# First stage of a GNN kernel: index tables loaded first, weight loads on two queues, and columns of two vectors picked out by VectorE

## The chip, the cores and the metric

The kernel runs on one core of a Trainium2 chip. The metric is the device time of one execution in microseconds, the median over runs. Engines are called PE (TensorE), DVE (VectorE), ACT (ScalarE), POOL (GpSimd) and SP (SyncE, which here only issues DMAs). A queue is the list of DMAs that one engine has issued; all queues are served by the core's 16 DMA engines.

## What is computed

Two graph layers over 50,000 nodes of 256 features and 12,500 edges: a two-step graph attention (GAT) with a layer norm ahead of it, and a GINE layer, with residuals and layer norms. Cut to what the first stage serves:

```python
h = (x - mu) / jnp.sqrt(var + LN_EPS) * ln_w + ln_b
h = jax.nn.elu(_gat_conv(h, edge_index, W1, att_src1, att_dst1, b1, H1, C1, True))
x = _layernorm(x + _gat_conv(h, edge_index, W2, att_src2, att_dst2, b2, 1, D, False))
msg = jax.nn.relu(x[src] + edge_attr)
z = x + jax.ops.segment_sum(msg, dst, num_segments=N)
h = jax.nn.relu(z @ mW1 + mb1) @ mW2 + mb2
x = _layernorm(x + _layernorm_affine(x + jax.nn.relu(h), gamma, beta))
```

The attention softmax and the sums run over edges grouped by `dst`, which is sorted.

## The kernel before

The program is a row of stages, each closed by a barrier of all engines: `prepare`, `dense` (all nodes, in tiles of 512 rows), the softmax and messages of the two attention steps, and `gine` over the edges. Only `prepare` is touched.

`prepare` does three things. It loads `src` and `dst` as tables of 98 rows of 128 edges (`rows`, four of them: `src`, `dst`, `dst` one edge on, `dst` one edge back), from which VectorE makes flags and index columns, with four transposes on PE. It loads all weights. And it folds the layer norm's gain and bias into the weights: `ln_w` scales the rows of `W1` (`w1n`, whose first row is taken off the others), and `ln_b` times `W1` on PE gives a bias.

The weights are stored shifted by one row: `w1n[:, 0, :]` holds rows 1 to 128 of `W1`, `w1n[0:127, 1, :]` rows 129 to 255, and the last row is filled later with a computed bias (`z_bias`). `mw1n` is the same for the second layer. `lnwn` is `ln_w` in the same shifted order, one number to a partition, `lnb` is `ln_b`, one number to a partition and half, and `lnw0` is `ln_w[0]` on all partitions.

The order of the work is fixed by hand. SP issues 25 loads (L313), all counted by `w_in`, then nine table loads (L329, `tab_in`; two of the three big ones of `dst` and the one of `src` have 97 whole rows, one has 96, the others are single part rows), then the store of `dst_dram` (L332), the two loads of `prev_col` (L336, L338) and the transfer of `z_bias` into the last row of `w1n` (L343, `last_in`). VectorE waits for `tab_in`, works on the tables (L379 to L400), waits for `w_in` and then runs a chain of weight arithmetic in which nearly every instruction waits for the one before (`link`). PE's matmuls with `ln_b` (L472) start when `lnb_cols` is made (L404).

Of the kernel before, what the change touches and what calls it, by code (L numbers as in the profile page):

```python
# [28 lines left out]
ALU = mybir.AluOpType  # L29
# [5 lines left out]
AX_X = mybir.AxisListType.X  # L35

P = 128
# [200 lines left out]
def prepare(nc, k, src, dst, ln_w, ln_b, g_w1, att_src1, att_dst1, g_b1, g_w2, att_src2, att_dst2,  # L238
# [3 lines left out]
    H, C, HC, D, KC, MC, T, E, LAST = k.H, k.C, k.HC, k.D, k.KC, k.MC, k.T, k.E, k.LAST  # L242
    ctx, sb, sem = phase(nc, "prepare")
    with ctx:
        w_in, tab_in, tab_set = sem("w_in"), sem("tab_in"), sem("tab_set")
        ident_set, ones_set, prev_set = sem("ident_set"), sem("ones_set"), sem("prev_set")
        dv, beta_ps, tr_ps, dst_out = sem("dv_step"), sem("beta_ps"), sem("tr_ps"), sem("dst_out")
        prev_in = sem("prev_in")
        lnb = sb("lnb", [P, KC])
        lnb_cols = sb("lnb_cols", [P, KC, P])  # L250
        k.w1, k.w2 = sb("w1", [P, KC, HC]), sb("w2", [P, MC, D + 2])
        w1n, mw1n = sb("w1n", [P, KC, HC]), sb("mw1n", [P, KC, D])
        lnwn, lnw0 = sb("lnwn", [P, KC]), sb("lnw0", [P, 1])
        w1row0, mw1row0 = sb("w1row0", [P, HC]), sb("mw1row0", [P, D])
        mb2row = sb("mb2row", [P, D])
        ones_f = sb("ones_f", [P, P])
# [5 lines left out]
        att = sb("att", [P, 2, HC])  # L262
        prod = sb("prod", [P, HC])
        a1_const, a1_rest = sb("a1_const", [P, 2 * H]), sb("a1_rest", [P, 2 * H])
        b1row = sb("b1row", [P, HC])
        b2row = sb("b2row", [P, D])
        betaw = sb("betaw", [P, HC])

        rows = sb("rows", [T, 4, P], I32)
# [4 lines left out]
        block = ctx.enter_context(nc.Block())  # L274

        def row(a):
            return a.rearrange("(a n) -> a n", a=1)

        n_w = 25

        @block.sync
        def _(sp):
            with nc.allow_non_contiguous_dma(reason="columns of gains, last rows"):
                loads = [
                    (k.w1[:, :, :], g_w1.rearrange("(c p) n -> p c n", p=P)),
                    (k.w2[:, :, 0:D], g_w2.rearrange("(c p) n -> p c n", p=P)),
                    (k.mw1[:, :, :], m_w1.rearrange("(c p) n -> p c n", p=P)),
                    (k.mw2[:, :, :], m_w2.rearrange("(c p) n -> p c n", p=P)),
                    (lnb[:, :], ln_b.rearrange("(c p) -> p c", p=P)),
                    (att[:, 0, :], att_src1.rearrange("h c -> (h c)").partition_broadcast(P)),  # L290
                    (att[:, 1, :], att_dst1.rearrange("h c -> (h c)").partition_broadcast(P)),
                    (b1row[:, :], g_b1.partition_broadcast(P)),
                    (b2row[:, :], g_b2.partition_broadcast(P)),
                    (k.gamma[:, :], gamma.partition_broadcast(P)),
                    (k.beta[:, :], beta.partition_broadcast(P)),
                    (k.att2[:, 0, :], att_src2.rearrange("a c -> (a c)").partition_broadcast(P)),
                    (k.att2[:, 1, :], att_dst2.rearrange("a c -> (a c)").partition_broadcast(P)),
                    (w1n[:, 0, :], g_w1[1:P + 1, :]),
                    (w1n[0:P - 1, 1, :], g_w1[P + 1:D, :]),
                    (mw1n[:, 0, :], m_w1[1:P + 1, :]),  # L300
                    (mw1n[0:P - 1, 1, :], m_w1[P + 1:D, :]),
                    (lnwn[:, 0:1], ln_w[1:P + 1].rearrange("(p a) -> p a", a=1)),
                    (lnwn[0:P - 1, 1:2], ln_w[P + 1:D].rearrange("(p a) -> p a", a=1)),
                    (lnw0[:, :], ln_w[0:1].partition_broadcast(P)),
                    (w1row0[:, :], g_w1[0:1, :].rearrange("a n -> (a n)").partition_broadcast(P)),
                    (mw1row0[:, :], m_w1[0:1, :].rearrange("a n -> (a n)").partition_broadcast(P)),
                    (mb2row[:, :], m_b2.partition_broadcast(P)),
                    (mw1n[P - 1:P, 1, :], row(m_b1)),
                    (k.mb1_col[:, :], m_b1.rearrange("(c p) -> p c", p=P)),
                ]  # L310
                assert len(loads) == n_w
                for to, of in loads:
                    sp.dma_start(to, of).then_inc(w_in[0], 16)  # L313

                sp.wait_ge(tab_set[0], 1)
                full = (T - 1) * P
                tables = [
                    (rows[0:T - 1, 0, :], src[0:full].rearrange("(t e) -> t e", e=P)),
                    (rows[T - 1:T, 0, 0:LAST], row(src[full:E])),
                    (rows[0:T - 1, 1, :], dst[0:full].rearrange("(t e) -> t e", e=P)),  # L320
                    (rows[T - 1:T, 1, 0:LAST], row(dst[full:E])),
                    (rows[0:T - 1, 2, :], dst[1:full + 1].rearrange("(t e) -> t e", e=P)),
                    (rows[T - 1:T, 2, 0:LAST - 1], row(dst[full + 1:E])),
                    (rows[0:1, 3, 1:P], row(dst[0:P - 1])),
                    (rows[1:T - 1, 3, :], dst[P - 1:full - 1].rearrange("(t e) -> t e", e=P)),
                    (rows[T - 1:T, 3, 0:LAST + 1], row(dst[full - 1:E])),
                ]
                for to, of in tables:
                    sp.dma_start(to, of).then_inc(tab_in[0], 16)  # L329

                sp.wait_ge(dv[0], 1)
                sp.dma_start(k.dst_dram[:, :], rows_f[:, 1, :]).then_inc(dst_out[0], 16)  # L332
                sp.wait_ge(dst_out[0], 16)

                sp.wait_ge(prev_set[0], 1)
                sp.dma_start(k.prev_col[P - 1:P, 1:T], k.dst_dram[0:T - 1, P - 1:P].rearrange("t a -> a t"))\  # L336
                    .then_inc(prev_in[0], 16)
                sp.dma_start(k.prev_col[P - 33:P - 32, 1:T], k.dst_dram[0:T - 1, P - 1:P].rearrange("t a -> a t"))\  # L338
                    .then_inc(prev_in[0], 16)
                sp.wait_ge(prev_in[0], 32)  # L340

                sp.wait_ge(last_set[0], 1)
                sp.dma_start(w1n[P - 1:P, 1, :], z_bias[:, :]).then_inc(last_in[0], 16)  # L343
                sp.wait_ge(last_in[0], 16)

        @block.gpsimd
        def _(pool):
            nc.gpsimd.memset(rows[:, 0, :], 0)
            nc.gpsimd.memset(rows[:, 1, :], NO_NODE)
            nc.gpsimd.memset(rows[:, 2, :], 2 * NO_NODE)  # L350
            nc.gpsimd.memset(rows[:, 3, :], NO_NODE).then_inc(tab_set[0], 1)
            nc.gpsimd.memset(k.ident[:, :], 0.0).then_inc(ident_set[0], 1)
            pool.wait_ge(ident_set[0], 1)
            nc.gpsimd.affine_select(out=k.ident[:, :], in_=k.ident[:, :], compare_op=ALU.not_equal,
                                    fill=1.0, base=0, pattern=[[-1, P]], channel_multiplier=1)\
                .then_inc(ident_set[0], 1)
            nc.gpsimd.memset(k.half[:, :], -0.5)
            nc.gpsimd.memset(k.a1n[:, :, :], 0.0)
            nc.gpsimd.memset(k.eps[:, :], LN_EPS)
            nc.gpsimd.memset(k.minus_one[:, :], -1.0)  # L360
            nc.gpsimd.memset(ones_f[:, :], 1.0)
            nc.gpsimd.memset(k.ones[:, :].bitcast(F32), 1.0)
            nc.gpsimd.memset(k.fix_bias[:, :].bitcast(F32), 0.0)
            nc.gpsimd.memset(k.row_bias[:, :, :, :].bitcast(F32), 0.0).then_inc(ones_set[0], 1)
            nc.gpsimd.memset(k.prev_col[:, :], -1.0).then_inc(prev_set[0], 1)

        @block.vector
        def _(dve):
            v = nc.vector
            n = [0]  # L370

            def link(ins):

                n[0] += 1
                ins.then_inc(dv[0], 1)
                dve.wait_ge(dv[0], n[0])

            dve.wait_ge(tab_in[0], 9 * 16)
            link(v.tensor_copy(rows_f[:, :, :], rows[:, :, :]))  # L379
# [19 lines left out]
            v.tensor_copy(k.last_idx[:, :], k.psum[2][:, 0:T])  # L399
            link(v.tensor_copy(k.dst_col[:, :], k.psum[3][:, 0:T]))  # L400

            dve.wait_ge(w_in[0], n_w * 16)
            for c in range(KC):
                v.tensor_copy(lnb_cols[:, c, :], lnb[:, c:c + 1].broadcast_to([P, P]))  # L404
            link(v.tensor_copy(betaw[:, :], b1row[:, :]))
# [9 lines left out]
                link(v.tensor_reduce(k.w2[:, :, D + j], att2_prod[:, :, :], AX_X, ALU.add))  # L415
            v.memset(row_b[:, 1, :], 0.0)
            link(v.tensor_tensor(row_b[:, 0, 0:D], k.psum[5][:, 0:D], b2row[:, :], ALU.subtract))
            v.tensor_copy(row_b[:, 1, 0:D], mb2row[:, :])
            for j in range(2):
                link(v.tensor_tensor(att2_prod[:, j, :], row_b[:, 0, 0:D], k.att2[:, j, :], ALU.mult))  # L420
            link(v.tensor_reduce(row_b[:, 0, D:D + 2], att2_prod[:, 0:2, :], AX_X, ALU.add))
            link(v.tensor_scalar(w1row0[:, :], w1row0[:, :], lnw0[:, 0:1], None, ALU.mult))
            for c, upto in ((0, P), (1, P - 1)):
                v.scalar_tensor_tensor(w1n[0:upto, c, :], w1n[0:upto, c, :], lnwn[0:upto, c:c + 1], w1row0[0:upto, :],
                                       ALU.mult, ALU.subtract)
# [1739 lines left out]
```

## Time and profile before

| | us |
|---|---|
| median of 3 runs | 3573.64 |
| lowest, highest | 3573.59, 3578.17 |
| profiled execution, its own time | 3573.93 |
| its span, first to last instruction | 3572.2 |

Over the span PE is busy 85%, DVE 82%, ACT 64%, POOL 67%. These are means over all stages; in the first 89 us, the `prepare` stage, PE and ACT do next to nothing, and VectorE works in its second half only. For a change to this stage the page's totals say little, and its own waits, DMA stretches and timelines are to be read.

### The profile page before, as it was taken

Reading aid. Unit: us, or ns where it says so; the run is one execution under the profiler, and the core shown is the slowest. Engines: PE = TensorE matmul, PEld = TensorE weight load, DVE = VectorE, ACT = ScalarE, POOL = GpSimd, SP = SyncE. Lnnn points to the kernel's source line nnn. Section 1 sums busy time; section 2 is a strip of 40 time slices with the busy share of each in tenths; the row PEclk is TensorE's granted clock in tenths of the full one; section 3 lists DMA queues with packets and bytes.
Section 4 is the critical chain, followed back from the end, with each engine's and each line's share of the span. In section 5 each row is a group of like instructions: output and inputs, shape, how many; then the busy total and the mean of one; then the engine's idle time right before and its main releaser. Section 6 shows DMA issues by size and latency. Waiting matters only on the chain. (4 is left out here: it accounts for less than half of the span.)

```text
span 3572.2 us, 67543 instructions
## 1 busy us (share of the span) xinstructions
PE 3049.9 (85%) x18733; PEld 2612.4 (73%) x18733; DVE 2921.3 (82%) x5785; ACT 2273.9 (64%) x4514; POOL 2385.9 (67%) x2430
## 2 busy tenths in 40 slices
PE   0799999999999999999999992699999701658996
PEld 0688888888888888888888881588888601327775
DVE  3588888888888888888888886899999755757887
ACT  0677777777777777777777771355656401765554
POOL 0577777777777777777777761366666573767886
PEclk8899999999999999999999996899999955999999
DMA  1333333343333334334333421244344333865443
GB/s 51 113 128 126 136 138 132 128 145 133 125 138 136 132 129 145 132 125 138 135 132 130 144 101 53 72 117 120 119 122 123 95 100 91 274 223 151 147 151 98
DMA packets 292090, 458.18 MB, mean 128 GB/s; under 512 B 34680, under 2 KB 206987, under 8 KB 291800
## 3 DMA queue, kind: packets, MB, share of 16 engines
q1 hardware_dynamic: 259068, 374.80, 32.0%
q0 software_dynamic: 32928, 82.38, 6.9%
q8 instruction: 27, 0.44, 0.1%
q14 instruction: 67, 0.55, 0.1%
HBM read 205.01 MB, written 259.62 MB: 130 GB/s over the span
## 5 line engine op out<-in xcount | busy, mean ns | idle before, releaser
L1389 POOL TENSOR_TENSOR dense_elu_lo<-dense_elu,dense_elu_hi 128x512 fp32r<-128x512 f32 x392 | 519.6, 1334 | 256.7 <-ACT dense_elu_hi L1322 256.5
L1208 PE MATMUL bank<-w_part,dense_elu_lo 128*128 128x256 f32 x1568 | 441.7, 282 | 0.0
L1207 PE MATMUL bank<-w_part,dense_elu_hi 128*128 128x256 f32 x1568 | 441.3, 281 | 0.0
L1206 PE MATMUL bank<-w_part,dense_elu_hi 128*128 128x256 f32 x1568 | 441.2, 281 | 0.0
L1379 POOL TENSOR_TENSOR dense_ve_rstd_shift<-dense_ve_rstd_shift,minus_half 128x4 f32<-128x4 f32 x392 | 399.2, 1018 | 32.7
L1171 PE MATMUL bank<-dense_xt_hi,w1n_part 128*128 128x512 f32 x784 | 319.7, 408 | 5.1 <-DVE dense_xt_lo L1463 4.7
L1172 PE MATMUL bank<-dense_xt_lo,w1n_part 128*128 128x512 f32 x784 | 310.7, 396 | 0.0
L1173 PE MATMUL bank<-dense_xt_hi,w1n_part 128*128 128x512 f32 x784 | 310.2, 396 | 0.0
L1322 ACT ACTIVATE dense_elu_hi<-dense_elu 128x512 fp32r<-128x512 f32 x392 | 246.7, 630 | 94.7 <-DVE dense_elu L1483 94.7
L1207 PEld LDWEIGHTS bank<-w_part,dense_elu_hi 128*128 128x128 f32 x1568 | 296.0, 189 | 8.7
L1208 PEld LDWEIGHTS bank<-w_part,dense_elu_lo 128*128 128x128 f32 x1568 | 297.2, 190 | 0.0
L1206 PEld LDWEIGHTS bank<-w_part,dense_elu_hi 128*128 128x128 f32 x1568 | 296.8, 189 | 0.0
L1483 DVE SCALAR_TENSOR_TENSOR dense_elu<-dense_elu,bank 128x512 f32<-128x512 f32 x392 | 264.7, 675 | 31.5 <-ACT dense_elu L1311 20.4
L1311 ACT ACTIVATE dense_elu<-bank,minus_one 128x512 f32<-128x512 f32 x392 | 254.5, 674 | 9.6 <-PE bank L1173 9.6
L1427 DVE BATCH_NORM_STATS2 dense_sums<-dense_v 128x6 f32<-128x512 f32 x392 | 257.6, 698 | 0.3
L1463 DVE TENSOR_TENSOR dense_xt_lo<-bank,dense_xt_hi 128x512 fp32r<-128x512 f32 x196 | 133.7, 682 | 128.3 <-ACT dense_xt_hi L1275 128.3
L914 POOL TENSOR_TENSOR gat_messages_msg_lo<-gat_messages_msg,gat_messages_msg_hi 128x512 fp32r<-128x512 f32 x98 | 126.4, 1290 | 165.0 <-ACT gat_messages_msg_hi L857 165.0
L1206 PE MATMUL bank<-mw_part,dense_hid_hi 128*128 128x256 f32 x784 | 221.7, 283 | 0.0
L1208 PE MATMUL bank<-mw_part,dense_hid_lo 128*128 128x256 f32 x784 | 221.6, 283 | 0.0
L1207 PE MATMUL bank<-mw_part,dense_hid_hi 128*128 128x256 f32 x784 | 220.4, 281 | 0.0
L1398 POOL TENSOR_TENSOR dense_x1b<-dense_y,beta 128x1024 f32<-128x1024 f32 x98 | 214.8, 2192 | 0.0
L1292 ACT ACTIVATE dense_v<-dense_v,dense_ve_rstd_shift 128x256 f32<-128x256 f32 x392 | 202.9, 596 | 12.7 <-DVE dense_ve_rstd_shift L1434 12.7
(323 smaller groups left out, 10240.2 us busy)
## 6 DMA issues: line engine op xcount, KB each, us to landing
dense_x<-in_x SPq DMA_DIRECT2D x97, 512.0 KB
h_dram<-dense_h SPq DMA_DIRECT2D x97, 512.0 KB, 3.8
x_dram<-dense_y SPq DMA_DIRECT2D x97, 512.0 KB, 3.3
out<-dense_v SPq DMA_DIRECT2D x97, 512.0 KB, 3.1
ht_dram<-dense_ends_t SPq DMA_DIRECT2D x98, 256.0 KB, 2.1
gat_messages_ht<-ht_dram SPq DMA_DIRECT2D x98, 256.0 KB
x_own_dram<-dense_edge_ends SPq DMA_DIRECT2D x98, 128.0 KB, 2.8
ends_dram<-gat_messages_ends SPq DMA_DIRECT2D x98, 128.0 KB, 1.7
```

Source lines behind the costliest of these rows:

```text
L1171: pe.matmul(to, w[0][:, c, ch], chunk(hi[:, c, :, :]), start=(c == 0), stop=False)
L1172: pe.matmul(to, w[0][:, c, ch], chunk(lo[:, c, :, :]), start=False, stop=False)
L1173: last = pe.matmul(to, w[1][:, c, ch], chunk(hi[:, c, :, :]), start=False, stop=(c == KC - 1))
L1206: pe.matmul(part, hi[:, m, 2 * q + r, :], w[0][:, m, 0:D], start=False, stop=False)
L1207: pe.matmul(part, hi[:, m, 2 * q + r, :], w[1][:, m, 0:D], start=False, stop=False)
L1208: last = pe.matmul(part, lo[:, m, 2 * q + r, :], w[0][:, m, 0:D], start=False, stop=(r == 1 and m == chunks - 1))
L1311: act.activation(elu[item.slot(2)][:, m, :, 0:p], bank_cols(h_bank[m % 2], p), ACT.Exp, bias=k.minus_one[:, 0:1])\
L1322: act.activation(elu_hi[item.slot(2)][:, m, :, 0:p], elu[item.slot(2)][:, m, :, 0:p], ACT.Copy)\
L1379: pool.tensor_tensor(rstd[n][s][0:p, :], ve[n][s][0:p, :], k.half[0:p, :], ALU.pow)\
L1389: pool.tensor_tensor(elu_lo[s][:, m, :, 0:p], elu[s][:, m, :, 0:p], elu_hi[s][:, m, :, 0:p].bitcast(F32), ALU.subtract)\
L1427: last = dve.bn_stats(sums[n][s][0:p, q, :], two(t, q, p).rearrange("p r d -> p d r"))
L1483: dve.scalar_tensor_tensor(e, e, 1.0, bank_cols(h_bank[m % 2], p), ALU.min, ALU.max)\
```

## The change

The table loads come first on SP. The weight loads are split into two lists: `w_loads`, 13 transfers issued by ACT and counted by `w_in`, and `m_loads`, 9 transfers issued by SP behind the tables and counted by a new semaphore `m_in`, for which VectorE waits only where it first needs one of them. The three element loads into `lnwn` and `lnw0` and the one into `lnb` are gone: `ln_b` and `ln_w` are loaded as whole rows to every partition (`ln_rows`, one column wider and zero there), multiplied by the identity matrix and summed along the row, which leaves in partition p its own element, shifted by one for `ln_w`. `mb1_col` is loaded at SP's end.

```diff
+        w_loads = [
+            (k.w1[:, :, :], g_w1.rearrange("(c p) n -> p c n", p=P)),
+            (ln_rows[:, 0, 0:D], ln_b.partition_broadcast(P)),
+            (ln_rows[:, 1, 0:D], ln_w.partition_broadcast(P)),
+            (b1row[:, :], g_b1.partition_broadcast(P)),
+            (k.w2[:, :, 0:D], g_w2.rearrange("(c p) n -> p c n", p=P)),
...
+            (w1n[:, 0, :], g_w1[1:P + 1, :]),
+            (w1n[0:P - 1, 1, :], g_w1[P + 1:D, :]),
...
+        @block.scalar
+        def _(act):
+            with nc.allow_non_contiguous_dma(reason="columns of gains"):
+                for to, of in w_loads:
+                    act.dma_start(to, of).then_inc(w_in[0], 16)
...
-                    (lnb[:, :], ln_b.rearrange("(c p) -> p c", p=P)),
...
-                    (lnwn[:, 0:1], ln_w[1:P + 1].rearrange("(p a) -> p a", a=1)),
-                    (lnwn[0:P - 1, 1:2], ln_w[P + 1:D].rearrange("(p a) -> p a", a=1)),
-                    (lnw0[:, :], ln_w[0:1].partition_broadcast(P)),
...
-                for to, of in loads:
-                    sp.dma_start(to, of).then_inc(w_in[0], 16)
-
...
                 for to, of in tables:
                     sp.dma_start(to, of).then_inc(tab_in[0], 16)
+                for to, of in m_loads:
+                    sp.dma_start(to, of).then_inc(m_in[0], 16)
...
                 sp.dma_start(w1n[P - 1:P, 1, :], z_bias[:, :]).then_inc(last_in[0], 16)
+                sp.dma_start(k.mb1_col[:, :], m_b1.rearrange("(c p) -> p c", p=P)).then_inc(mb1_in[0], 16)
                 sp.wait_ge(last_in[0], 16)
+                sp.wait_ge(mb1_in[0], 16)
...
-            dve.wait_ge(w_in[0], n_w * 16)
+            dve.wait_ge(w_in[0], len(w_loads) * 16)
+            dve.wait_ge(ident_set[0], 2)
+            dve.wait_ge(prev_set[0], 1)
+            ident = k.ident[:, :].unsqueeze(1).broadcast_to([P, KC, P])
+            for j in range(2):
+                last = v.tensor_tensor(ln_picked[:, KC * j:KC * (j + 1), :],
+                                       ln_rows[:, j, j:j + D].rearrange("p (c e) -> p c e", c=KC), ident, ALU.mult)
+            pick(last)
+            v.tensor_reduce(lnb[:, :], ln_picked[:, 0:KC, :], AX_X, ALU.add)
+            pick(v.tensor_reduce(lnwn[:, :], ln_picked[:, KC:2 * KC, :], AX_X, ALU.add))
...
+            dve.wait_ge(m_in[0], len(m_loads) * 16)
             v.tensor_copy(row_b[:, 1, 0:D], mb2row[:, :])
```

On SP, at the start of the program, the rows before are these (in the names, `prepare_w` is `k.w1` and then `k.w2`, `att` is `k.att2`, `prepare_rows` are the index tables; a shape is partitions by elements):

```order
L313 DMA prepare_b2row<-in_L_gnn_b 128x256
L313 DMA gamma<-in_L_gnn_gamma 128x256
L313 DMA beta<-in_L_gnn_beta 128x256
L313 DMA att<-in_L_gnn_att_src 128x256
L313 DMA att<-in_L_gnn_att_dst 128x256
L313 DMA prepare_w1n<-in_L_gnn_W 128x512
L313 DMA prepare_w1n<-in_L_gnn_W 127x512
L313 DMA prepare_mw1n<-in_L_gnn_W 128x256
L313 DMA prepare_mw1n<-in_L_gnn_W 127x256
L313 DMA prepare_lnwn<-in_L_gnn_ln_w 128x1
L313 DMA prepare_lnwn<-in_L_gnn_ln_w 127x1
L313 DMA prepare_lnw<-in_L_gnn_ln_w 128x1
```

And on SP now, from the last table loads to the end of the stage's issues:

```order
L331 DMA prepare_rows<-in_dst 96x128
L331 DMA prepare_rows<-in_dst 1x85
L333 DMA prepare_mb2row<-in_L_gnn_b 128x256
L333 DMA prepare_mw1row<-in_L_gnn_W 128x256
L333 DMA prepare_mw1n<-in_L_gnn_W 128x256
L333 DMA prepare_mw1n<-in_L_gnn_W 127x256
L333 DMA prepare_mw1n<-in_L_gnn_b 1x256
L333 DMA mw<-in_L_gnn_W 128x2x256 x2
L333 DMA gamma<-in_L_gnn_gamma 128x256
L333 DMA beta<-in_L_gnn_beta 128x256
L336 DMA dst_dram<-prepare_rows_f 98x128
L340 DMA prev_col<-dst_dram 1x97x1
```

The tables stand ahead of every weight load now, and nine loads stand between them and the store of `dst_dram`.

On ACT, which issued nothing in this stage before, the middle and end of its list now reads:

```order
L312 DMA prepare_w<-in_L_gnn_W 128x4x256
L312 DMA att<-in_L_gnn_att_src 128x256
L312 DMA att<-in_L_gnn_att_dst 128x256
L312 DMA prepare_b2row<-in_L_gnn_b 128x256
L312 DMA prepare_w1n<-in_L_gnn_W 128x512
L312 DMA prepare_w1n<-in_L_gnn_W 127x512
L312 DMA prepare_w1row<-in_L_gnn_W 128x512
L312 DMA prepare_att<-in_L_gnn_att_src 128x512
L312 DMA prepare_att<-in_L_gnn_att_dst 128x512
```

The load of 127 rows of `W1` stands in this queue, with three loads behind it. On every engine the order of all later stages is as it was.

## Rows read from the trace of the kernel before

**Rows 1.** Waits of all engines in 0 to 110 us: total, times, longest.

```profile
DVE prepare_rows_f L379 <- DMA prepare_rows<-in_dst: 46.6, 1, 46.6
```

**Rows 2.** Timeline of SP's issues, 0 to 92 us: start us, us taken.

```profile
0.74 0.96 SPq L313 DMA_DIRECT2D prepare_w<-in_L_gnn_W  x2
...
7.58 2.05 SPq L313 DMA_DIRECT2D prepare_w1n<-in_L_gnn_W  x2
9.67 8.54 SPq L313 DMA_DIRECT2D prepare_mw1n<-in_L_gnn_W  x2
18.25 8.79 SPq L313 DMA_DIRECT2D prepare_lnwn<-in_L_gnn_ln_w  x2
27.08 5.24 SPq L313 DMA_DIRECT2D prepare_lnw<-in_L_gnn_ln_w  x1
...
34.54 3.34 SPq L329 DMA_DIRECT2D prepare_rows<-in_src  x2
37.92 5.59 SPq L329 DMA_DIRECT2D prepare_rows<-in_dst  x7
47.02 0.33 SPq L332 DMA_DIRECT2D dst_dram<-prepare_rows_f  x1
...
49.34 0.58 SPq L338 DMA_DIRECT2D prev_col<-dst_dram  x1
```

**Rows 3.** Stretches; the last two columns are busy share of 16 DMA engines, GB/s.

```profile
2.00:9.00 7.00, 0.00 (x0) 0.00 (x0) 0.00 (x0) 0.00 (x0) 1.79 (x10) 1.00 1.00 324
9.00:16.00 7.00, 0.00 (x0) 0.00 (x0) 0.00 (x0) 0.00 (x0) 0.00 (x0) 1.00 0.56 143
...
19.00:26.00 7.00, 0.00 (x0) 0.00 (x0) 0.00 (x0) 0.00 (x0) 0.00 (x0) 1.00 0.07 25
...
27.00:32.00 5.00, 0.00 (x0) 0.00 (x0) 0.00 (x0) 0.00 (x0) 0.00 (x0) 1.00 0.08 23
32.00:33.00 1.00, 0.00 (x0) 0.00 (x0) 0.00 (x0) 0.00 (x0) 0.00 (x0) 1.00 0.08 1
...
38.00:43.00 5.00, 0.00 (x0) 0.00 (x0) 0.00 (x0) 0.00 (x0) 0.00 (x0) 1.00 0.08 21
```

**Rows 4.** DMA issues of 0 to 90 us with their size each.

```profile
prepare_w1n<-in_L_gnn_W SPq DMA_DIRECT2D x1, 254.0 KB
...
prepare_mw1n<-in_L_gnn_W SPq DMA_DIRECT2D x1, 127.0 KB
prepare_rows<-in_dst SPq DMA_DIRECT2D x2, 48.5 KB
...
prepare_rows<-in_src SPq DMA_DIRECT2D x1, 48.5 KB
```

**Rows 5.** Timeline of VectorE in the stage: start us, us taken.

```profile
46.57 0.43 DVE L379 CAST prepare_rows_f<-prepare_rows 98x512 f32<-98x512 int32 x1 [46.57 <-DMA prepare_rows<-in_dst]
...
51.31 0.36 DVE L404 COPY prepare_lnb_cols<-prepare_lnb 128x128 f32<-128x128 f32 x2
...
56.67 0.68 DVE L409 SCALAR_TENSOR_TENSOR prepare_z_bias<-prepare_betaw,prepare_b1row 1x512 f32<-1x512 f32 x1
...
63.48 0.29 DVE L418 COPY prepare_row_b<-prepare_mb2row 128x256 f32<-128x256 f32 x1
...
66.51 0.42 DVE L426 TENSOR_TENSOR prepare_mw1n<-prepare_mw1n,prepare_mw1row 128x256 f32<-128x256 f32 x1
...
71.01 0.70 DVE L441 TENSOR_SCALAR w_part<-prepare_w 128x1032 fp32r<-128x1032 f32 x1
...
87.45 0.42 DVE L459 TENSOR_REDUCE prepare_prod<-prepare_prod 128x1 f32<-128x256 f32 x1
87.90 0.15 DVE L460 TENSOR_SCALAR att_const<-prepare_prod 128x1 f32<-128x1 f32 x1
```

**Rows 6.** Stretches after the stage: PE, PEld, DVE, ACT, POOL busy, granted clock, DMA.

```profile
97.70:110.00 12.30, 6.65 (x26) 4.88 (x27) 2.49 (x6) 2.93 (x6) 4.51 (x6) 0.50 0.39 127
110.00:120.00 10.00, 6.77 (x29) 5.20 (x29) 5.20 (x10) 7.12 (x13) 4.72 (x6) 0.84 0.00 1
```

More of the change, by code:

```diff
@@ L247, in prepare @@
         dv, beta_ps, tr_ps, dst_out = sem("dv_step"), sem("beta_ps"), sem("tr_ps"), sem("dst_out")
-        prev_in = sem("prev_in")
+        prev_in, m_in, picked, mb1_in = sem("prev_in"), sem("m_in"), sem("picked"), sem("mb1_in")
         lnb = sb("lnb", [P, KC])
+        ln_rows = sb("ln_rows", [P, 2, D + 1])
+        ln_picked = sb("ln_picked", [P, 2 * KC, P])
         lnb_cols = sb("lnb_cols", [P, KC, P])
@@ L252, in prepare @@
         w1n, mw1n = sb("w1n", [P, KC, HC]), sb("mw1n", [P, KC, D])
-        lnwn, lnw0 = sb("lnwn", [P, KC]), sb("lnw0", [P, 1])
+        lnwn = sb("lnwn", [P, KC])
         w1row0, mw1row0 = sb("w1row0", [P, HC]), sb("mw1row0", [P, D])
@@ L277, in row @@
             return a.rearrange("(a n) -> a n", a=1)
-        n_w = 25
+        w_loads = [
[4 more added lines that the diff above has]
+            (k.w2[:, :, 0:D], g_w2.rearrange("(c p) n -> p c n", p=P)),
+            (k.att2[:, 0, :], att_src2.rearrange("a c -> (a c)").partition_broadcast(P)),
+            (k.att2[:, 1, :], att_dst2.rearrange("a c -> (a c)").partition_broadcast(P)),
+            (b2row[:, :], g_b2.partition_broadcast(P)),
+            (w1n[:, 0, :], g_w1[1:P + 1, :]),
+            (w1n[0:P - 1, 1, :], g_w1[P + 1:D, :]),
+            (w1row0[:, :], g_w1[0:1, :].rearrange("a n -> (a n)").partition_broadcast(P)),
+            (att[:, 0, :], att_src1.rearrange("h c -> (h c)").partition_broadcast(P)),
+            (att[:, 1, :], att_dst1.rearrange("h c -> (h c)").partition_broadcast(P)),
+        ]
@@ new lines, in prepare @@
+        m_loads = [
+            (mb2row[:, :], m_b2.partition_broadcast(P)),
+            (mw1row0[:, :], m_w1[0:1, :].rearrange("a n -> (a n)").partition_broadcast(P)),
+            (mw1n[:, 0, :], m_w1[1:P + 1, :]),
+            (mw1n[0:P - 1, 1, :], m_w1[P + 1:D, :]),
+            (mw1n[P - 1:P, 1, :], row(m_b1)),
+            (k.mw2[:, :, :], m_w2.rearrange("(c p) n -> p c n", p=P)),
+            (k.mw1[:, :, :], m_w1.rearrange("(c p) n -> p c n", p=P)),
+            (k.gamma[:, :], gamma.partition_broadcast(P)),
+            (k.beta[:, :], beta.partition_broadcast(P)),
+        ]
@@ L281, in _ @@
+        @block.scalar
[3 more added lines that the diff above has]
+                    act.dma_start(to, of).then_inc(w_in[0], 16)
         @block.sync
         def _(sp):
[L283 to L288, printed above, removed]
-                    (lnb[:, :], ln_b.rearrange("(c p) -> p c", p=P)),
[L290 to L301, printed above, removed]
-                    (lnwn[:, 0:1], ln_w[1:P + 1].rearrange("(p a) -> p a", a=1)),
-                    (lnwn[0:P - 1, 1:2], ln_w[P + 1:D].rearrange("(p a) -> p a", a=1)),
-                    (lnw0[:, :], ln_w[0:1].partition_broadcast(P)),
[L305 to L311, printed above, removed]
-                for to, of in loads:
-                    sp.dma_start(to, of).then_inc(w_in[0], 16)
@@ L315, in _ @@
+            with nc.allow_non_contiguous_dma(reason="columns of biases, last rows"):
                 sp.wait_ge(tab_set[0], 1)
@@ L364, in _ @@
             nc.gpsimd.memset(k.row_bias[:, :, :, :].bitcast(F32), 0.0).then_inc(ones_set[0], 1)
+            nc.gpsimd.memset(ln_rows[:, :, D:D + 1], 0.0)
             nc.gpsimd.memset(k.prev_col[:, :], -1.0).then_inc(prev_set[0], 1)
@@ L376, in link, with pick @@
                 dve.wait_ge(dv[0], n[0])
+            picks = [0]
+            def pick(ins):
+                picks[0] += 1
+                ins.then_inc(picked[0], 1)
+                dve.wait_ge(picked[0], picks[0])
             dve.wait_ge(tab_in[0], 9 * 16)
@@ L421, in _ @@
             link(v.tensor_reduce(row_b[:, 0, D:D + 2], att2_prod[:, 0:2, :], AX_X, ALU.add))
-            link(v.tensor_scalar(w1row0[:, :], w1row0[:, :], lnw0[:, 0:1], None, ALU.mult))
+            link(v.tensor_scalar(w1row0[:, :], w1row0[:, :], ln_rows[:, 1, 0:1], None, ALU.mult))
             for c, upto in ((0, P), (1, P - 1)):
```

## The prediction

> **What bounds the kernel now.** The kernel has no single bound over its span: it is a row of stages with a barrier between them, and the change touches only the first one, `prepare`. So I read that stage and ask what ended it. The table of waits for the first 110 us [rows 1] gives one large wait of VectorE: 46.6 us for the index tables, before it has done anything. VectorE's timeline [rows 5] then shows three pieces: table work from 46.57 to 51.31 (4.74 us), a chain of weight arithmetic from 51.31, its last instruction at 87.90, ended at 88.05 (36.7 us). The barrier and the next stage follow at once. Nothing else in the stage runs that long, so whatever moves the 51.31 moves the end of the stage by as much.
>
> Why do the tables come so late? SP's issue timeline [rows 2] has all 25 weight transfers first and the nine tables last, at 34.54. The issues are not even: most take about half a microsecond, but the pair into `mw1n` takes 8.54 us, the pair into `lnwn` 8.79 and `lnw0` 5.24. The stretches of the trace [rows 3] say what happened there. In 2 to 9 us the sixteen DMA engines are all busy and move 324 GB/s. In 19 to 26 they are 0.07 busy at 25 GB/s, in 27 to 32 0.08 at 23 GB/s, in 38 to 43 0.08 at 21 GB/s. A share of 0.07 is one engine of sixteen (0.0625) plus a little. The sizes [rows 4] tell which transfers these are: the 254.0 KB one (127 rows of `g_w1`), at 25 GB/s 10.4 us; the 127.0 KB one (127 rows of `m_w1`), at 23 GB/s 5.7 us; and the three tables of 97 rows, 48.5 KB each, together 149 kB, at 21 GB/s 7.1 us. A transfer of 127 or 97 rows goes through one DMA engine, and a queue that is full for that one engine holds back what is issued after it. So the first stage is bound by one DMA engine, about 23 us of the 46, and not by SP's issuing.
>
> By the Trainium skill (DMA: Bandwidth & Descriptors, "Why a DMA increments its semaphore by 16 and not by 1") a transfer uses the largest number of engines up to 16 that divides its outer size, and always the lowest-numbered ones; for 127 and 97 that is one engine, the same one each time. The shares above agree with the first half; that a second queue's transfers land on the same engine no row here shows.
>
> **The change, part by part.** I write T for the time at which the weight arithmetic starts (now 51.31). It needs the tables' 4.74 us behind it, and all 13 loads of the list on ACT's queue (`w_in`).
>
> *Removed.* The column loads of `ln_w` and `ln_b` and the load of `lnw0`: almost no bytes, but the stretch 32 to 33 us moved 1 GB/s [rows 3], so about 1 us of the transfers' time was theirs.
>
> *Moved.* The tables go first on SP. The other 22 transfers are split: 11 of the old ones and two new broadcasts on ACT, 9 on SP behind the tables, 2 stay late or move there (`mb1_col` to the end). What matters is the time each list needs on the one engine that everything passes. I work it out from rates: transfers over all engines at the 324 GB/s of 2 to 9 us; those made of 1 KB broadcast rows at the 143 GB/s of 9 to 16 us, the stretch in which, by the order of issue, the five from `b2row` to `att2` ran [rows 3]; the one-engine ones as above.
> ACT's list, by its shapes (128 rows of 512 floats are 256 KB): `w1` 512 KB, `w2` 512, `b1row`, `w1n`'s first half and `w1row0` 256 each, `att` 512, together 2304 KB, and 640 KB of 1 KB broadcasts (two for `ln_rows`, two for `att2`, `b2row`). 2304 KB at 324 give 7.3 us, 640 KB at 143 give 4.6, the 127-row one 10.4: 22.3 us.
> Tables: 7.1 plus 0.5 for the 96-row table and the single rows: 7.6 us.
> SP's list behind them: `mw1`, `mw2` and the first half of `mw1n`, 640 KB at 324, 2.0 us; four broadcasts (`mb2row`, `mw1row0`, `gamma`, `beta`), 512 KB at 143, 3.7; the 127-row one 5.7: 11.4 us.
>
> The first bytes move at full rate at 2.0 us [rows 3], although SP's first issue is at 0.74 [rows 2]. If SP's second list gets nothing of the engine before the weights are in, the weights are in at 2.0 + 22.3 + 7.6 + 0.5 (semaphore) = 32.4. If it gets its whole share first, they are in at 43.8. The tables themselves are no later than the end of the first sum, 32.4, which with 4.74 gives 37.1; inside the same bracket. The trace has no stretch in which two such queues share an engine, so I take the middle, 38.1.
>
> This arithmetic can be tried on the kernel before: 2944 KB at 324 (9.3), 896 KB of broadcasts at 143 (6.4), 10.4, 5.7 and 7.6, with 2.0 and 0.5: 41.9, where the tables were in at 46.57. It is 4.7 us short; about 1 is the removed element loads, and 3.7 are holes. The new order will have some holes too: I add half, 1.8, and get T = 39.9.
>
> *Added on VectorE.* Two multiplies of 128x256 and two reduces of 128x256, right after T. The nearest rows are the elementwise L426 at 0.42 us and the reduce L459, also 0.42 [rows 5]: 4 x 0.42 = 1.7 us, fully on the path since PE's first matmul waits for the result. It could be 1.4 if the pairs overlap, or 2.5 if picking against the identity runs at twice L426's time. GpSimd's one more memset is done long before.
>
> *Added waits.* VectorE now waits for `m_in` before L418, which stands 63.48 − 51.31 = 12.2 us into the arithmetic [rows 5], so at 39.9 + 1.7 + 12.2 = 53.8. Everything on SP's lists should be in by 43.8 to 47.5, so 6 us or more to spare; without that cover each microsecond of lateness costs one, for VectorE has nothing else to do. Behind the nine loads in SP's queue now stand the store of `dst_dram`, the two loads of `prev_col` and the `z_bias` transfer. Store and loads took from 47.02 to 49.92 before [rows 2]; now they start once the nine are issued, say 44, and end by 50. `z_bias` is ready at 39.9 + 1.7 + (57.35 − 51.31) = 47.6, so it goes at 50 and lands by 53, while VectorE asks for it at 39.9 + 1.7 + (71.01 − 51.31) = 61.3 [rows 5]. Nothing there ends the stage. `mb1_col` at SP's end is hidden under VectorE's last 25 us.
>
> *After the stage.* The order of all later instructions is unchanged. TensorE's granted clock is 0.50 of full, its lower level 1.2 GHz, from 97.70 to 110.00 and 0.84 on average to 120.00 [rows 6], after a stage in which PE has only a few small matmuls. Its idle stretch before `dense` keeps its length, so I charge nothing; if the clock came back at the same absolute time as now, `dense` would run 10 us more at half clock, and as its first tiles are mostly waiting (6.65 us of PE work in 12.3) that could cost up to 3.
>
> *Sum.* Saved: 51.31 − 39.9 − 1.7 = 9.7 us. The profiled execution took 3573.93 (span 3572.2 and 1.7 around it), the median of the three runs is 3573.64. 3573.93 − 9.7 = 3564.2; against the median 3563.9. I predict **3564**.
>
> The Trainium skill (DMA: Bandwidth & Descriptors, "Issuing engines are not separate DMA queues") says that DMAs from different issuers run on the same 16 engines and that a second issuer only saves the time to initiate. That speaks against the split. By it alone the engine's total stays, and the split gains nothing over the new order on one queue. The forecast agrees with it: its gain comes from work that VectorE no longer does behind the whole drain, and from holes.
>
> **Rivals.**
> 1. *The late weights.* SP's nine loads are drained evenly with ACT's, so the weights come in last: T = 43.8 with 0 to 2 us of holes, saving 51.31 − 44.8 − 1.7 = 4.8, time 3569, within what can't be told from no change. For it: 1 KB rows against 2 KB rows in the other queue, and the tables' 97-row pieces are over early if they come first. Against: SP's nine stand behind the tables. The skill's page (same title, "SWDGE vs HWDGE vs iDMA") has each engine take turns between its queues by packets of up to about 4 KB; by that rule bytes would be shared evenly and this rival would hold.
> 2. *Two engines, not one.* ACT's 127-row load falls on another DMA engine than SP's, or the two queues fill each other's holes. Then T is 2.0 + 22.3 + 0.5 = 24.8, saved 24.8, time 3549. For it: the engines stood 0.56 busy in 9 to 16 us, so there is slack. Against: all one-engine transfers of SP ran one after the other at 0.07 to 0.08.
> 3. *Slower: `m_in` ends the stage.* Rows of two queues that alternate on one engine cost twice: SP's 7.6 + 11.4 become 38, with ACT's 22.3 the last load lands at 62.8, plus 3.7 of holes 66.5. VectorE's L418 then starts at 66.5 instead of 63.48, the stage ends 3 us later: 3577. It decides from a landing of 63.5 on. Nothing in the rows shows such a doubling.
> 4. *Nothing is gained*, since the tables are late for the same reason. Against: they need 7.6 us of the engine and are first in their queue.
>
> **How the numbers follow.** Three runs lie within 0.15%; 0.2% (7.1 us) is about what a measurement can tell from no change, so faster means below 3566.5, or T below 42.5. Forecast (T from 32.4 to 42.5, 3557 to 3566.5): 0.60. Late weights (3567 to 3570): 0.24, most of it "same". Two engines (3549 to 3553): 0.10. Slower: 0.04. Nothing gained: 0.02. So faster 0.70, same 0.26, slower 0.04. Range: the low end reaches half-way to the two-engine case, 3552, the high end takes in the late weights, 3570.
>
> **What would show each step.** VectorE's first instruction well before 32 us, its wait for the tables no longer the last; then a second wait, for `w_in`, that ends at about 40; a stretch at share 0.07 of at least 10 us before it; four picks of 0.4 us; no wait for `m_in`; then 36.7 us of arithmetic, VectorE's last instruction of the stage ending at 78.3 instead of 88.05. It would be wrong if VectorE waited for `m_in`, if no one-engine stretch were left, or if `dense` were not simply shifted.

## The result and the profile after

The changed kernel takes 3562.49 us (median of six runs, 3559.68 to 3562.87), the kernel before beside it 3574.3 (six runs, 3573.03 to 3578.17). The ratio is 0.9961, 95% interval 0.9949 to 0.9972: 11.8 us less, by the interval 10 to 18. In the profiled execution the span is 3560.3 us where it was 3572.2.

First the waits of 0 to 110 us in the changed kernel (us in total, times, longest), the row that answers to [rows 1]:

```profile
DVE prepare_rows_f L394 <- DMA prepare_rows<-in_dst: 30.6, 1, 30.6
```

VectorE still waits for the index tables first, 30.6 us instead of 46.6. Now its timeline (start us, us taken), to be held beside [rows 5]:

```profile
35.04 0.25 DVE L415 COPY dst_col<-bank 128x98 f32<-128x98 f32 x1
35.32 0.76 DVE L422 TENSOR_TENSOR prepare_ln_picked<-prepare_ln_rows,ident 128x256 f32<-128x256 f32 x2
36.12 0.42 DVE L425 TENSOR_REDUCE prepare_lnb<-prepare_ln_picked 128x2 f32<-128x256 f32 x1
36.45 0.41 DVE L426 TENSOR_REDUCE prepare_lnwn<-prepare_ln_picked 128x2 f32<-128x256 f32 x1
36.90 0.36 DVE L428 COPY prepare_lnb_cols<-prepare_lnb 128x128 f32<-128x128 f32 x2
...
48.99 0.30 DVE L443 COPY prepare_row_b<-prepare_mb2row 128x256 f32<-128x256 f32 x1
...
56.53 0.70 DVE L466 TENSOR_SCALAR w_part<-prepare_w 128x1032 fp32r<-128x1032 f32 x1
...
73.42 0.15 DVE L485 TENSOR_SCALAR att_const<-prepare_prod 128x1 f32<-128x1 f32 x1
```

The reader is to see that no idle time stands ahead of any of these; a row that had some would end in brackets with it. The picks start at 35.32, right behind the table work: the weights were in before the tables had been worked on. The picks take 36.90 − 35.32 = 1.58 us. From L428 to the end of the stage are 73.57 − 36.90 = 36.67 us, where it was 36.74 from L404: the chain is unchanged, it only starts 14.4 us earlier, and neither `m_in` (L443) nor `last_in` (L466) holds it up.

The issue timelines of ACT and SP in the changed kernel, to be held beside [rows 2]:

```profile
5.20 1.25 ACTq L312 DMA_DIRECT2D prepare_w1n<-in_L_gnn_W  x2
6.49 10.41 ACTq L312 DMA_DIRECT2D prepare_w1row<-in_L_gnn_W  x1
```

```profile
1.39 0.97 SPq L331 DMA_DIRECT2D prepare_rows<-in_src  x2
2.40 17.55 SPq L331 DMA_DIRECT2D prepare_rows<-in_dst  x7
...
23.59 7.82 SPq L333 DMA_DIRECT2D prepare_mw1n<-in_L_gnn_b  x1
...
33.38 0.42 SPq L336 DMA_DIRECT2D dst_dram<-prepare_rows_f  x1
39.57 0.78 SPq L340 DMA_DIRECT2D prev_col<-dst_dram  x1
```

The long issues are those that stand behind a one-engine transfer: ACT's behind the 127 rows of `W1`, SP's among the tables and behind the 127 rows of `m_w1`. The stretches (last two columns: busy share of the DMA engines, GB/s), to be held beside [rows 3]:

```profile
2.00:9.00 7.00, 0.00 (x0) 0.00 (x0) 0.00 (x0) 0.00 (x0) 1.83 (x11) 1.00 0.81 253
...
13.00:17.00 4.00, 0.00 (x0) 0.00 (x0) 0.00 (x0) 0.00 (x0) 0.00 (x0) 1.00 0.07 24
...
24.00:29.00 5.00, 0.00 (x0) 0.00 (x0) 0.00 (x0) 0.00 (x0) 0.00 (x0) 1.00 0.07 25
30.00:32.00 2.00, 0.00 (x0) 0.00 (x0) 1.30 (x6) 0.00 (x0) 0.00 (x0) 1.00 0.07 24
```

One engine of sixteen still works alone for much of the stage, at the same 24 to 25 GB/s in total, although two queues now feed it. So the second queue's one-engine transfer landed on the same engine: the share stays at 0.07 while both have such a transfer open. The DMA packets of the stretch from 13 to 17 us, by queue, show it directly (packets, MB, share of 16 engines; q10 is ACT's queue, whose packets are here rows of 2 KB, q1 is SP's, with the 512-byte rows of the tables):

```profile
q10 hardware_dynamic: 39, 0.08, 5.1%
q1 hardware_dynamic: 39, 0.02, 1.8%
```

Both queues move in the same stretch, with as many packets each. A queue alone is faster: in the kernel before, where SP's was the only one, the engine took 85 rows of 2 KB in the seven microseconds from 19 to 26, 12 per us, and here it takes 10 per us and as many small ones between them. The packets of SP's queue in that stretch of the kernel before:

```profile
q1 hardware_dynamic: 85, 0.17, 6.5%
```

**What became of it after the stage.** ScalarE's rows near the end of `dense` and at the start of `gine` in the kernel before:

```profile
2160.72 0.45 ACT L1331 ACTIVATE dense_hid_hi<-bank 128x336 fp32r<-128x336 f32 x1 [7.36 <-PE bank L1208]
...
3221.68 0.63 ACT L2018 ACTIVATE gine_x_src<-gine_attr 128x512 f32<-128x512 f32 x1 [21.52 <-DVE gine_attr L2067]
```

and the same two in the changed kernel:

```profile
2146.18 0.45 ACT L1356 ACTIVATE dense_hid_hi<-bank 128x336 fp32r<-128x336 f32 x1 [7.33 <-PE bank L1233]
...
3209.20 0.63 ACT L2043 ACTIVATE gine_x_src<-gine_attr 128x512 f32<-128x512 f32 x1 [21.47 <-DVE gine_attr L2092]
```

The lead is 14.5 us near the end of `dense`, 12.5 at `gine` and 11.9 at the end. Whether these 2.6 us belong to the change is asked below (the changed kernel again).

### The profile page after: what moved, and what is told of

It reads as the page before. It is cut to its first block and busy times, and to the rows that moved or that the text cites. A ratio compares the mean times of both kernels' runs of the same rounds, so it can differ in the third digit from the quotient of the medians.

```text
span 3560.3 us, 67549 instructions
## 1 busy us (share of the span) xinstructions
PE 3051.4 (86%) x18733; PEld 2612.3 (73%) x18733; DVE 2924.1 (82%) x5789; ACT 2275.2 (64%) x4514; POOL 2384.2 (67%) x2431
```

## The experiments

Theory A, from the prediction: the first stage waits for one DMA engine, through which every transfer with 127 or 97 rows passes, and the time of the stage is the sum of the work on that engine ahead of VectorE's two waits. Rival B: what counts is issue time, and so the second queue. Rival C: small rows are no faster on sixteen engines. Rival D: the element loads of `ln_w` and `ln_b` were what cost. I call the time at which VectorE starts behind both waits T (35.32 in the changed kernel, 51.31 before). The kernel before beside these runs had medians of 3576.39, 3576.29 and 3576.13 us in the three batches.

| run | tables in, us | T, us | median, us | ratio to before, interval |
|---|---|---|---|---|
| before (profile) | 46.57 | 51.31 | | |
| changed (profile) | 30.58 | 35.32 | 3562.49 | 0.9961 (0.9949 to 0.9972) |
| rows split | 11.91 | 19.46 | 3546.8 | 0.9916 (0.9902 to 0.9929) |
| `W1`'s 127 rows behind the tables | 21.14 | 31.31 | 3556.57 | 0.9948 (0.9933 to 0.9964) |
| columns by DMA | 18.41 | 37.78 | 3560.93 | 0.9958 (0.9942 to 0.9973) |
| one queue | 11.88 | 32.07 | 3556.29 | 0.9945 (0.993 to 0.9961) |
| before, rows split | 25.57 | 30.31 | 3555.4 | 0.9936 (0.9923 to 0.995) |
| before, tables first | 11.77 | 46.52 | 3570.92 | 0.9985 (0.9975 to 0.9994) |
| rows split, one queue | 6.48 | 21.40 | 3546.76 | 0.9918 (0.9904 to 0.9931) |
| changed, again | 30.28 | 35.02 | 3561.79 | 0.9956 (0.9943 to 0.997) |
| only the weights' rows split | 22.01 | 26.75 | 3552.56 | 0.9938 (0.9921 to 0.9954) |
| only the tables' rows split | 12.45 | 32.63 | 3558.72 | 0.9952 (0.9936 to 0.9969) |

### Rows split

```diff
-            (w1n[0:P - 1, 1, :], g_w1[P + 1:D, :]),
+            (w1n[0:112, 1, :], g_w1[P + 1:P + 113, :]),
+            (w1n[112:P - 1, 1, :], g_w1[P + 113:D, :]),
...
-                    (rows[0:T - 1, 0, :], src[0:full].rearrange("(t e) -> t e", e=P)),
+                    (rows[0:T - 2, 0, :], src[0:full - P].rearrange("(t e) -> t e", e=P)),
+                    (rows[T - 2:T - 1, 0, :], row(src[full - P:full])),
```

The same is done for `mw1n` and for the two `dst` tables.

> The changed kernel with its 127-row loads cut in 112 and 15 rows and each 97-row table load cut in 96 rows and 1, so that no large transfer goes through one DMA engine. Theory A (the stage waits for one DMA engine that drains the 127-row load and the tables): no stretch at share 0.07 before the weight arithmetic, which starts at 17 to 20 us instead of 35.3; time 3545 to 3548. Rival B (the gain of the change is issue time and two queues, the rows' split does not matter): the arithmetic still starts at 33 us or later and the time stays at 3562. Rival C (contention: all 16 engines on small rows are no faster): start between 25 and 33.

Measured: T 19.46, time 3546.8, 29.6 us below the kernel before. Its stretches and VectorE's first rows:

```profile
2.00:9.00 7.00, 0.00 (x0) 0.00 (x0) 0.00 (x0) 0.00 (x0) 1.83 (x11) 1.00 0.80 259
...
13.00:17.00 4.00, 0.88 (x4) 0.61 (x4) 2.41 (x13) 0.00 (x0) 0.00 (x0) 1.00 1.08 303
```

```profile
11.91 0.43 DVE L399 CAST prepare_rows_f<-prepare_rows 98x512 f32<-98x512 int32 x1 [11.91 <-DMA prepare_rows<-in_dst]
...
19.46 0.76 DVE L427 TENSOR_TENSOR prepare_ln_picked<-prepare_ln_rows,ident 128x256 f32<-128x256 f32 x2 [2.85 <-issue]
```

The stretch from 13 to 17 us, one engine at 24 GB/s in the changed kernel, has all engines at 303. The `[2.85 <-issue]` of the last row is idle time for which the profile names no releaser; in the code VectorE waits there for `w_in`, so I read it as the wait for the weights. Theory A stands, B and C fall. This version beats both kernels.

### The 127 rows of W1 behind the tables

```diff
-            (w1n[0:P - 1, 1, :], g_w1[P + 1:D, :]),
...
+                sp.dma_start(w1n[0:P - 1, 1, :], g_w1[P + 1:D, :]).then_inc(w_in[0], 16)
                 for to, of in m_loads:
```

> The changed kernel with the 127-row load of W1 on SP's queue behind the tables instead of on ACT's. Theory A with rows of two queues taken in turn: the one engine has the same work ahead of the weights, but the tables no longer take turns with 2 KB rows; they are in by 10 to 14 us, their 4.7 us are hidden, and the arithmetic starts when the weights are in, 30 to 32 us instead of 35.3; time 3557 to 3559. Rival (the tables were late for another reason, such as SP's blocked issuing or table size): tables still in at about 30, start 35 or later, time 3562.

Measured: T 31.31 and 3556.57, as expected, the table work hidden and the wait for the weights last. But the tables were in at 21.14, not 10 to 14: they took turns on the engine with its sixteenth of ACT's list too. By the terms of the prediction that is 2.0 + 11.9 (ACT's list without the 127 rows) + 7.6 + 0.5 = 22.0.

### Columns by DMA

```diff
-            (ln_rows[:, 0, 0:D], ln_b.partition_broadcast(P)),
-            (ln_rows[:, 1, 0:D], ln_w.partition_broadcast(P)),
+            (lnb[:, :], ln_b.rearrange("(c p) -> p c", p=P)),
+            (lnwn[:, 0:1], ln_w[1:P + 1].rearrange("(p a) -> p a", a=1)),
+            (lnwn[0:P - 1, 1:2], ln_w[P + 1:D].rearrange("(p a) -> p a", a=1)),
+            (lnw0[:, :], ln_w[0:1].partition_broadcast(P)),
```

and the four picks are gone.

> The changed kernel with the columns of ln_w and ln_b loaded element by element again (on ACT's queue) and no picks. Theory A: the picks cost 1.6 us of VectorE and the element loads about 1 to 2 us of the one engine, so nearly even: start of lnb_cols 35 to 38 (36.9 in the changed kernel), time 3561 to 3564. Rival D (the element loads were what made the first stage slow): start 42 or later, time 3568 or more.

Measured: `lnb_cols` at 37.78 against 36.90 with the picks, 3560.93 us. D falls: the element loads and the picks cost the same within a microsecond. The picking of the columns by VectorE is worth nothing that can be measured.

### One queue

```diff
-        @block.scalar
-        def _(act):
-            with nc.allow_non_contiguous_dma(reason="columns of gains"):
-                for to, of in w_loads:
-                    act.dma_start(to, of).then_inc(w_in[0], 16)
...
+                for to, of in w_loads:
+                    sp.dma_start(to, of).then_inc(w_in[0], 16)
                 for to, of in m_loads:
```

> The changed kernel with ACT's 13 loads on SP's queue, between the tables and SP's nine: one queue, same loads. Theory A: the one engine has the same work ahead of the weights (tables 7.6, ACT's list 22.3), the tables are in by 10 to 12 us and hidden, the arithmetic starts at 31 to 34 us, not later than with two queues (35.3); time 3558 to 3562. Rival B (the second queue is what gains): start 40 or later, time 3567 or more.

Measured: T 32.07, 3556.29 us. With one queue VectorE's arithmetic starts 3.3 us earlier than with two. SP's issues and VectorE's first rows of it:

```profile
2.37 6.30 SPq L325 DMA_DIRECT2D prepare_rows<-in_dst  x7
8.71 0.41 SPq L327 DMA_DIRECT2D prepare_w<-in_L_gnn_W  x1
```

```profile
11.88 0.43 DVE L390 CAST prepare_rows_f<-prepare_rows 98x512 f32<-98x512 int32 x1 [11.88 <-DMA prepare_rows<-in_dst]
...
32.07 0.76 DVE L418 TENSOR_TENSOR prepare_ln_picked<-prepare_ln_rows,ident 128x256 f32<-128x256 f32 x2 [15.49 <-issue]
```

The seven table issues take 6.30 us where they took 17.55, the tables are in 18.7 us earlier, and their 4.7 us of work lie under the wait for the weights. B falls in the strong form: the second queue doesn't gain, it costs, since it brings the tables in last. That rests on T in the two profiles; the medians, 3556.29 against 3562.49 and 3561.79, point the same way, with intervals that overlap in part.

### The kernel before with its rows split

The same split as above, on the kernel before.

> The kernel before with nothing changed but the row split (127 rows as 112 and 15, each 97 rows as 96 and 1): one queue, tables last, element loads kept. Theory A: the stretches at share 0.07 (23 us) are gone; the tables are in at 22 to 26 us instead of 46.57 and the arithmetic starts at 27 to 31 instead of 51.31, so 20 to 24 us less than the kernel before. Rival D (element loads) or B (issuing): the tables are in at 40 or later, less than 7 us gained.

Measured: tables in at 25.57, T 30.31, 3555.4 us: 20.9 us below the kernel before, 21 by T. A dozen changed lines, with nothing reordered, gain more than the change.

### The kernel before with its tables first

The `tables` list with its loop stands ahead of `loads`.

> The kernel before with the nine table loads ahead of the 25 weight loads, all on SP. Theory A: the one engine's total stays, all of it lies ahead of the wait for the weights, and only the tables' 4.7 us are hidden: tables in by 12 us, arithmetic starts at 45 to 48 us instead of 51.31, 3 to 6 us less than before. Rival (the order of the tables is what gains in the changed kernel): arithmetic starts at 40 or earlier, 10 us or more gained.

Measured: T 46.52, 3570.92 us, 5.4 below the kernel before. The order alone hides the table work and nothing else. Together with splitting one wait in two it makes up the change: in 46.52 VectorE waits for all 25 loads, in the one-queue run above (32.07) for 13 of them. The other 14.4 us I put down to the loads that no longer stand ahead of T, the 127 rows of `m_w1` and their like; by the terms of the prediction SP's second list is 11.4 of them and the element loads about 1. No run splits the wait and changes nothing else.

### Rows split, one queue

Both edits above on the changed kernel.

> The changed kernel with the rows split and all loads on SP's queue, in the order tables, ACT's list, SP's nine. Theory A: with no engine overloaded, two queues gain only issue time, and in one queue the nine loads don't take turns with the weights: tables in at 7 to 9 us, arithmetic starts at 17.5 to 20 (19.5 with two queues), time within 2 us of the two-queue one. If issuing bounds by now: start 22 or later, 3 us slower.

Measured: tables in at 6.48, T 21.40, 3546.76 us, the same time as with two queues. T missed the range by 1.4 us. The likeliest reason, not tested, is the issuing: SP issued the last of ACT's list at 15.16 to 15.59 us. With the rows split the second queue has the earlier T, by 1.9 us, and the medians don't tell it.

### The changed kernel again

> The changed kernel itself, again, beside the kernel before on another chip or at another time. In its profile the stage gained 14.5 us and the execution 11.9. If the 2.6 us lost after the stage belong to the change, the difference is again 11 to 12.5 us; if they are chance of single executions (the clock's changes in the late stages), it is 13 to 16.

Measured: 3561.79 against 3576.29, 14.5 us, with T at 35.02 and a stage of the same length within 0.8 us. So the 2.6 us lost after the stage are not seen in the difference of the medians here. The intervals of the two measurements overlap widely, and the 14.4 us of the stage lie in both. The profiles say the same. From the stage's last VectorE instruction (into `att_const`) to the end of the span are 3484.2 us in the kernel before, 3486.7 in the changed kernel and 3485.1 in the same kernel again; in the kernel before with its rows split they are 3487.5, in the changed kernel on one queue 3483.5. Two executions of one kernel differ by 1.6 us there, and the larger and smaller values don't go with the order of the loads. That the first difference was smaller by chance of the late stages is what this supports; with a run-to-run spread of 3 to 7 us it is not shown more closely.

### Half a split

> The changed kernel with only the 127-row loads split (112 and 15 rows); the tables stay at 97 rows. Theory A with rows taken in turn: the one engine has the tables (7.6 us) and its sixteenth of ACT's list ahead of the weights and is done by 16 to 20, tables included; arithmetic starts at 20 to 24 us (35.3 in the changed kernel, 19.5 with both split); time 11 to 15 us below the changed kernel, 3547 to 3551. If the tables were the main load of that engine: start 28 or later.

Measured: tables in at 22.01, T 26.75, 3552.56 us, 2.8 us and 1.6 us above the top of what was expected. The expectation was not worked out by the terms: they give 2.0 + 11.9 + 7.6 + 0.5 = 22.0 for the tables and, since these come last, T 26.7.

> The changed kernel with only the tables split (96 rows and 1); the 127-row loads stay. Theory A: tables in at 9 to 13 us and hidden, but the engine still drains 10.4 us for W1's rows, now in turn with the 127 rows of m_w1 (5.7 us), which are no longer behind the tables: arithmetic starts at 26 to 31 us; time 4 to 9 us below the changed kernel, 3553 to 3558. Rival (once the tables are early nothing else matters): start at 20 or earlier.

Measured: tables in at 12.45, T 32.63, 3558.72 us, a miss of the same sort (26 to 31 and 3553 to 3558 were expected). With the tables out of the way, SP's nine loads compete with the weights. Without them, and without the tables, the weights would be in at 24.8 by the terms; with all of SP's 127-row transfer ahead 30.5. The other 2.1 us are of the split tables, of SP's broadcasts or of holes, which no run separates. The SP row of the load behind that transfer, and the packets of 28 to 32 us by queue:

```profile
7.44 11.31 SPq L336 DMA_DIRECT2D prepare_mw1n<-in_L_gnn_b  x1
```

```profile
q10 hardware_dynamic: 34, 0.06, 4.3%
q1 hardware_dynamic: 34, 0.03, 2.3%
```

Until just before T both queues still take the engine in turn, 34 packets each.

## Why the prediction came out as it did

**The bound.** One DMA engine, not issuing: shown by splitting the rows, in the changed kernel (T 35.32 to 19.46) and in the one before (51.31 to 30.31).

**T: the step that failed.** The prediction gave a bracket of 32.4 to 43.8 for the weights, took the middle, 38.1, added 1.8 for holes and came to 39.9. Measured: 35.32. That SP's nine loads would take half of their time on that engine ahead of the weights is the term that failed: they got nothing of it, because they stand behind the tables in SP's queue and the tables themselves lasted to the end. They lasted because the engine took rows in turn, not bytes: 39 packets of each queue from 13 to 17 us, and the 291 rows of the three tables are more than the 255 rows of ACT's list on that engine. So the order was wrong too: the forecast had the tables in well before 32 us and a second wait for `w_in` at about 40; in fact there is no second wait, the tables came last at 30.58 and VectorE's 4.7 us of table work lie wholly behind them. The prediction had this case in one sentence (32.4 and 4.74 are 37.1) and did not weigh it as the likeliest. Taken at its lower bound the sum was near, 1.8 us too long: 32.4 for the later of the two lists against 30.58. The same terms give 32.4 for the one-queue run's T (32.07 measured), 22.0 for the tables in the two runs in which they shared with ACT's list but not with its 127 rows (21.14 and 22.01). The holes, half of a 3.7 us residue of the old order, were not there.

**Picks.** 1.7 us forecast, 1.58 measured. **Added waits.** No wait for `m_in` or `last_in`, as forecast; `dst_dram` went at 33.38 and the second `prev_col` load was issued by 41.1, forecast 44 to 50.

**The sum.** The stage gained 88.05 − 73.57 = 14.5 us, not 9.7; the mis-sized term is T, by 4.6. The time forecast, 3564, lay nearer to the measured 3562.5 than this, and that is in part luck: the first measurement's 11.8 us and the profile's 11.9 are smaller than the stage's gain by what the late stages gave back. The second measurement has 14.5.

**The rivals.** Late weights (3569): no; `m_loads` got nothing of the shared engine ahead of the weights. The Trainium skill (DMA: Bandwidth & Descriptors, "SWDGE vs HWDGE vs iDMA") has a DMA engine take turns between its queues at packet boundaries, with packets of preferably at most 4096 B. The turns are there in the trace. An even sharing of bytes, which the prediction took from it, is not: from 13 to 17 us ACT's queue moved 0.08 MB and SP's 0.02. By an estimate from the terms, even bytes would have had the 149 kB of tables through when ACT had moved as much on that engine, and the sixteenth of its list alone is 184 KB, so near 20 us, not 30.58. Two engines (3549): no; both queues' rows passed in the stretches at share 0.07. The Trainium skill agrees, in "Why a DMA increments its semaphore by 16 and not by 1" of that page: a transfer that SP or ACT issues and that uses fewer than 16 engines takes the lowest-numbered ones. Slower through `m_in`: no. Nothing gained: no. The sentence of the Trainium skill in "Issuing engines are not separate DMA queues" of that page, that a second issuer saves only the time to initiate, agrees with the runs: one queue was not slower (3556.29), and here even the better.

## What to carry to other kernels

Look for stretches in which the DMA share is one over the number of engines: a transfer of 127 or 97 rows goes through one engine, holds up its queue, slows any other queue that needs that engine, and cutting it to a multiple of 16 rows and a rest (112 and 15, 96 and 1) was worth more than reordering and a second queue together. When two queues share such an engine, add up all of its work ahead of each wait, and ask which wait ends last; the queue with more and smaller rows is the one that suffers. What must come first belongs at the head of one queue, alone.

## What the runs showed of the hardware

- The DMA engine that two queues shared took about one row of each in turn, whatever their size: 39 packets of 2 KB rows and 39 of 512-byte rows in 13 to 17 us. The tables' times follow from it. The three 97-row tables, 291 rows of 512 bytes, need 7.1 us alone; beside ACT's list, whose rows on that engine number 104 before the 127 of `W1` and 24 after (counted from the shapes, a sixteenth of each 128-row-wise transfer), they were in at 30.58, about when all of those were through. Beside the same list without the 127 rows they were in at 21.14 and 22.01, at the head of one queue at 11.88.
- A one-engine transfer holds up the issues behind it in its queue, also of transfers that use all sixteen: ACT's issue of `w1row0` (128 rows) behind the 127 rows of `W1` took 10.41 us. On SP the issue of a single row behind the 127 rows of `m_w1` took 7.82, and the loads behind it waited.
- The clock of TensorE came back as before, relative to the stage's end: the granted clock at the start of `dense`, after a stage in which PE has only a few small matmuls, is 0.50 (the lower level, 1.2 GHz) and then 0.84 of full on average, as in [rows 6], some 14.5 us earlier, so shortening the stage cost nothing there:

```profile
83.00:95.50 12.50, 6.61 (x26) 4.84 (x27) 2.49 (x6) 3.05 (x7) 4.73 (x6) 0.50 0.40 128
95.50:105.50 10.00, 6.74 (x30) 5.18 (x29) 5.18 (x9) 7.13 (x13) 4.69 (x6) 0.84 0.00 1
```
